# Queries and keys turned by VectorE and a DRAM bounce in place of TensorE

## What was changed

VectorE turns 32x32 blocks of the scaled q and k of four heads at once (`tq`); SP stores the result to DRAM and loads it back with the blocks rearranged, so that the head dimension lies on the partitions (`qkT`, in SBUF). ScalarE multiplies q by its scale in place, and copies the high parts of q and k; VectorE subtracts for the low part of q, GpSimd for the low part of k. `turn_qk` goes. The `qkn` tile has two banks in place of four. The raw weights of the shared expert's first layer (`sh_raw`) lie in another place and are loaded after the last projection rather than in step 2, and the last step's order on ScalarE, GpSimd and TensorE is adapted. Some semaphores are merged.

```diff
+            def turn_heads(s, g, first):                      # SP
+                sp.wait_ge(tq_s, 2 * s + g + 1)
+                if not first:
+                    sp.wait_ge(qk_in[g], 64 * s)
+                sp.dma_start(qk_d[g], tq[:, :, :, :].rearrange("p b j c -> p b (j c)")).then_inc(tq_out, 16)
+                sp.wait_ge(tq_out, 32 * s + 16 * g + 16)
+                if not first:
+                    sp.wait_ge(q_lo, 2 * s + g - 1)
+                    sp.wait_ge(k_lo, 2 * s + g - 1)
+                elif g == 1:
+                    sp.wait_ge(wog_s, 2)
+                for b in range(B):
+                    sp.dma_start(qkT[b * R:(b + 1) * R, 1 - g, :, :, :, :].rearrange("p a j h c -> p a (j h c)"),
+                                 qk_d[g, :, b, :].rearrange("(a r) n -> r a n", a=B)).then_inc(qk_in[g], 16)
...
-                if not middle and s == 2:
-                    sp.wait_ge(wog_s, 1)
-                    sp.dma_start(sh_raw[:, :, :], w13T[E, :, :].rearrange("(c p) n -> p c n", p=P)).then_inc(sh_in, 16)
+                if proj_on:
+                    for g in range(2):
+                        turn_heads(s, g, first=(not middle and s == 0))
...
             sp.wait_ge(ss_s, 4 * NT)
+            sp.dma_start(sh_raw[:, :, :], w13T[E, :, :].rearrange("(c p) n -> p c n", p=P)).then_inc(sh_in, 16)
...
+            def keys_low(u, g, upar):                         # POOL
+                heads = slice(g * HPG, (g + 1) * HPG)
+                pool.wait_ge(qk_hi, 6 * u + 3 * g + 3)
+                pool.tensor_tensor(by_block(kTl[:, upar, heads, :]), turned_heads(g, 1),
+                                   by_block(kTh[:, upar, heads, :]).bitcast(F32), ALU.subtract).then_inc(k_lo, 1)
...
                 power(4 * s, first=(not middle and s == 0))
+                if attn_on:
+                    keys_low(s - 1, 0, 1 - par)
+                    keys_low(s - 1, 1, 1 - par)
...
             def heads_T(u, g, par, middle):                   # ACT
-                act.wait_ge(tr_s, 4 * u + 2 * g + 1)
+                act.wait_ge(qk_in[g], 64 * (u + 1))
...
-                act.activation(qTh[:, g * HPG:(g + 1) * HPG, :], psT[0][:, :], ACT.Copy, scale=qks[:, 0:1])\
+                q = qkT[:, 1 - g, :, 0, :, :].rearrange("p a h c -> p a (h c)")
+                act.activation(q, q, ACT.Copy, scale=qks[:, 0:1]).then_inc(qk_hi, 1)
+                act.wait_ge(qk_hi, 6 * u + 3 * g + 1)
+                act.activation(by_block(qTh[:, g * HPG:(g + 1) * HPG, :]), turned_heads(g, 0), ACT.Copy)\
                    .then_inc(qk_hi, 1)
...
-                act.activation(kTh[:, par, g * HPG:(g + 1) * HPG, :], psT[1][:, :], ACT.Copy).then_inc(qk_hi, 1)
+                act.activation(by_block(kTh[:, par, g * HPG:(g + 1) * HPG, :]), turned_heads(g, 1), ACT.Copy)\
+                   .then_inc(qk_hi, 1)
...
-            def turn_qk(u, g, first):                         # PE
-                for b in range(2):
-                    pe.wait_ge(scaled, 4 * u + 2 * g + b + 1)
...
-                    for h in range(HPG):
-                        mm = pe.transpose(psT[b][:, h * P:(h + 1) * P], qkn[:, 2 * g + b, h * P:(h + 1) * P],
-                                          ident[:, :])
-                    mm.then_inc(tr_s, 1)
...
             def scores(u, g, first):
-                pe.wait_ge(trev, 4 * u + 2 * g + 2)
+                pe.wait_ge(q_lo, 2 * u + g + 1)
+                pe.wait_ge(k_lo, 2 * u + g + 1)
...
                 project(s, "q0", par, first)
-                if attn_on:
-                    turn_qk(u, 0, u_first)
...
                     scores(u, 0, u_first)
-                    turn_qk(u, 1, u_first)
                 project(s, "k0", par, first, s_out=out_on, group=counted)
...
             def scale(s, j, attn_on):                         # DVE
...
-                dve.tensor_tensor(qkn[:, j, :].rearrange("p (h d) -> p h d", d=P),
+                dve.tensor_tensor(qkn[:, j % 2, :].rearrange("p (h d) -> p h d", d=P),
                                   b[:, :].rearrange("p (h d) -> p h d", d=P),
                                   rnorm[:, :].unsqueeze(2).to_broadcast([P, HPG, P]), ALU.mult).then_inc(scaled, 1)
+                if j % 2:
+                    dve.wait_ge(scaled, n + 1)
+                    if attn_on or j >= 2:
+                        dve.wait_ge(tq_out, 32 * s + 16 * (j // 2))
+                    dve.transpose(tq[:, :, :, :].rearrange("p b n c -> p n b c"),
+                                  qkn[:, :, :].rearrange("p j (h b c) -> p (j h) b c", b=B, c=R)).then_inc(tq_s, 1)
...
-            def heads_low(u, g, upar, first):
+            def heads_low(u, g, first):
...
-                dve.scalar_tensor_tensor(out=qTl[:, heads, :].rearrange("p h d -> p (h d)"), in0=psT[0][:, :],
-                                         scalar=qks[:, 0:1], in1=qTh[:, heads, :].rearrange("p h d -> p (h d)").bitcast(F32),
-                                         op0=ALU.mult, op1=ALU.subtract).then_inc(trev, 1)
-                dve.wait_ge(qk_hi, 4 * u + 2 * g + 2)
-                dve.tensor_tensor(kTl[:, upar, heads, :].rearrange("p h d -> p (h d)"), psT[1][:, :],
-                                  kTh[:, upar, heads, :].rearrange("p h d -> p (h d)").bitcast(F32), ALU.subtract)\
-                   .then_inc(trev, 1)
+                dve.tensor_tensor(by_block(qTl[:, heads, :]), turned_heads(g, 0),
+                                  by_block(qTh[:, heads, :]).bitcast(F32), ALU.subtract).then_inc(q_lo, 1)
```

More of the change, by code:

```diff
@@ L55 @@
 RS = 24
+B = 4
+R = P // B
 def block_kernel(nc, x, xT, wqkvT, woT, wo, wgT, bg, qs, ks, gateT, w13T, w2T, out):
@@ L64, in block_kernel @@
     zero_d = nc.dram_tensor("zero_d", [P, D], F32, kind="Internal").ap()
+    qk_d = nc.dram_tensor("qk_d", [2, P, B, 2 * GRP // B], F32, kind="Internal").ap()
     with ExitStack() as ctx:
@@ L121, in block_kernel @@
         sq = sbuf(sa, "sq", [P, GRP])
-        qkn = sbuf(sa, "qkn", [P, 4, GRP])
+        qkn = sbuf(sa, "qkn", [P, 2, GRP])
+        tq = sbuf(sa, "tq", [P, B, 2 * HPG, R])
         se = ExitStack()
@@ L144, in block_kernel @@
         so.close()
-        sh_raw = sbuf(sa, "sh_raw", [P, DC, GRP])
+        qkT = sbuf(sa, "qkT", [P, 2, B, 2, HPG, R])
         xr = sbuf(sa, "xr", [P, 2, DG])
@@ L185, in block_kernel @@
         s1.close()
+        s6 = ExitStack()
+        sbuf(s6, "to_the_last_high_part", [P, E - 1, DC, GRP])
+        sh_raw = sbuf(s6, "sh_raw", [P, DC, GRP])
+        s6.close()
         w13h = sbuf(sb, "w13h", [P, E, DC, GRP], F32R)
@@ L243, in block_kernel @@
         wg_split = sem("wg_split")
-        qks_s = sem("qks_s")
         xt_in = [sem(f"xt_in{i}") for i in range(2)]
@@ L257, in block_kernel @@
         v_s = sem("v_s")
-        tr_s = sem("tr_s")
+        tq_s = sem("tq_s")
+        tq_out = sem("tq_out")
+        qk_in = [sem(f"qk_in{g}") for g in range(2)]
         qk_hi = sem("qk_hi")
-        trev = sem("trev")
+        q_lo = sem("q_lo")
+        k_lo = sem("k_lo")
         sim_s = sem("sim_s")
@@ L274, in block_kernel @@
         res_s = sem("res_s")
-        bn_s = sem("bn_s")
-        mv_s = sem("mv_s")
+        stats_s = sem("stats_s")
         ve_s = sem("ve_s")
@@ L280, in block_kernel @@
         wo_n_in = sem("wo_n_in")
-        gate_sum = sem("gate_sum")
         gate_centred = sem("gate_centred")
@@ L296, in block_kernel @@
         b_const = sem("b_const")
-        blk_s = sem("blk_s")
-        experts_s = sem("experts_s")
+        placed = sem("placed")
         scat = sem("scat")
@@ L405, in taken, with by_block, turned_heads @@
             return (res_s2 if kind(q0) == "sh" else wres_s), row(q, q0) + 1
+        def by_block(heads):
+            return heads.rearrange("p h (a c) -> p h a c", c=R)
+        def turned_heads(g, k):
+            return qkT[:, 1 - g, :, k, :, :].rearrange("p a h c -> p h a c")
         def stored(q, q0):
@@ L508, in store_rows @@
                 sp.dma_start(eo_d[bass.ds(w * P + T, P), :], zero_d).then_inc(zero_out, 16)
+            def turn_heads(s, g, first):
+                sp.wait_ge(tq_s, 2 * s + g + 1)
+                settled(sp)
+                if not first:
+                    sp.wait_ge(qk_in[g], 64 * s)
+                settled(sp)
+                sp.dma_start(qk_d[g], tq[:, :, :, :].rearrange("p b j c -> p b (j c)")).then_inc(tq_out, 16)
+                sp.wait_ge(tq_out, 32 * s + 16 * g + 16)
+                settled(sp)
+                if not first:
+                    sp.wait_ge(q_lo, 2 * s + g - 1)
+                    settled(sp)
+                    sp.wait_ge(k_lo, 2 * s + g - 1)
+                elif g == 1:
+                    sp.wait_ge(wog_s, 2)
+                settled(sp)
+                for b in range(B):
+                    sp.dma_start(qkT[b * R:(b + 1) * R, 1 - g, :, :, :, :].rearrange("p a j h c -> p a (j h c)"),
+                                 qk_d[g, :, b, :].rearrange("(a r) n -> r a n", a=B)).then_inc(qk_in[g], 16)
```

(106 more changed lines are left out.)

## The computation

```python
def attn(x, Wq, Wkv, q_scale, k_scale, Wg, bg, Wo):   # x 4 x 1024 x 512, 8 heads of 128
    q = l2norm(heads(x @ Wq.T)) * q_scale
    k = l2norm(heads((x @ Wkv.T)[..., :inner])) * k_scale
    v = heads((x @ Wkv.T)[..., inner:])
    # blocks of 128 rows; each looks at its own and the previous block
    sim = einsum('bhnid,bhnjd->bhnij', qb * 8.0, look_around(kb))
    attn = softmax(where(mask, sim, finfo.min))
    o = einsum('bhnij,bhnjd->bhnid', attn, look_around(vb))
    return (o * sigmoid(x @ Wg.T + bg)) @ Wo.T
x = layernorm(x + attn(x))
x = layernorm(x + moe(x))    # 8 experts, the best 2 of each token, and one shared expert
```

## Where the time went without the edit

| What | Value |
|---|---|
| Time, median of 3 (lowest to highest) | 1600.77 us (1597.9 to 1603.06) |
| Span of the profiled execution | 1601.2 us |
| Mean granted TensorE clock | 0.992 |
| PE busy | 1564.6 us (98%) |
| DVE busy | 938.9 us (59%) |
| ACT busy | 720.6 us (45%) |
| POOL busy | 680.9 us (43%) |
| q and k turned on PE (L1284), 512 matmuls | 66.5 us busy |

### Profiler output for the unedited kernel

One profiled execution on the slowest core, in us unless ns is written; L12 is line 12 of the kernel. 1 busy time (PEld: TensorE's weight loads), 2 busy tenths in 40 slices (PEclk: granted clock), 3 DMA queues, 4 the chain that ended last, 5 costly groups with the idle time before them and its releaser, 6 DMA issues.

```text
span 1601.2 us, 31929 instructions
## 1 busy us (share of the span) xinstructions
PE 1564.6 (98%) x9650; PEld 1384.2 (86%) x9651; DVE 938.9 (59%) x2563; ACT 720.6 (45%) x1626; POOL 680.9 (43%) x637
## 2 busy tenths in 40 slices
PE   7899999999999999999999999999899999999997
PEld 6899999989999999989999999987678888888886
DVE  5555555655556555665566555668545555555376
ACT  4434333443334433443334333446455555555454
POOL 3323333243333533334324433253355555555376
PEclk9999999999999999999999999999999999999999
DMA  8122111110111111111112111139688888999995
GB/s 289 57 60 64 36 34 34 44 54 33 33 33 59 39 33 33 43 55 33 33 33 60 38 33 33 40 118 242 144 203 224 214 217 218 215 217 216 276 364 198
DMA packets 100960, 176.27 MB, mean 110 GB/s; under 512 B 11742, under 2 KB 28638, under 8 KB 100336
## 3 DMA queue, kind: packets, MB, share of 16 engines
q1 hardware_dynamic: 79360, 134.76, 25.3%
q0 software_dynamic: 20064, 40.86, 14.1%
q10 hardware_dynamic: 1488, 0.04, 0.1%
HBM read 128.04 MB, written 57.02 MB: 116 GB/s over the span
## 4 chain that ended last, share of the span: by engine, by line
PE 88%; DMA 5%; POOL 2%; DVE 2%; issue 2%; SPq 1%; ACT 1%; POOLq 0%; DVEq 0%; ACTq 0%
PE bank L1251 32%; PE bank L1174 14%; PE bank L1349 12%; PE bank L1326 7%; PE bank L1202 6%; PE bank L1300 6%; PE bank L1284 3%; PE bank L1313 3%; PE bank L1150 2%; DMA w_raw<-in_w2T 1%; PE bank L1185 1%; DMA passing<-in_wqkvT 1%; DMA slot_d<-rec_last,slot_last 1%; DMA slot_t<-slot_d,blk_u 1%; DMA bx<-x_d,idxc 1%
## 5 line engine op out<-in xcount | busy, mean ns | idle before, releaser
L1251 PE MATMUL bank<-wh,xh 128*128 128x512 f32 (+2 forms) x896 | 338.3, 378 | 2.4 <-DVE wl L1465 2.4
L1251 PE MATMUL bank<-wl,xh 128*128 128x512 f32 (+2 forms) x896 | 327.6, 366 | 0.0
L1251 PE MATMUL bank<-wh,xl 128*128 128x512 f32 (+2 forms) x896 | 327.1, 365 | 0.0
L737 POOL TENSOR_TENSOR rnorm<-ssmax,nhalf 128x4 f32<-128x4 f32 x128 | 131.8, 1030 | 389.3 <-DVE ssmax L1503 384.0
L1251 PEld LDWEIGHTS bank<-wh,xh 128*128 128x128 f32 x896 | 170.0, 190 | 29.1 <-DVE wl L1465 1.6
L1251 PEld LDWEIGHTS bank<-wh,xl 128*128 128x128 f32 x896 | 169.8, 189 | 28.5
L1251 PEld LDWEIGHTS bank<-wl,xh 128*128 128x128 f32 x896 | 170.0, 190 | 22.6
L923 ACT ACTIVATE sq<-bank 128x512 f32<-128x512 f32 x128 | 75.9, 593 | 169.2 <-PE bank L1251 166.2
L1511 DVE TENSOR_TENSOR qkn<-bank,rnorm 128x512 f32<-128x512 f32 x128 | 88.4, 690 | 107.6 <-POOL rnorm L737 107.6
L1498 DVE TENSOR_REDUCE ssum<-sq 128x4 f32<-128x512 f32 x128 | 87.7, 685 | 104.5 <-ACT sq L923 95.5
L1349 PE MATMUL bank<-woh,oh 128*128 128x256 f32 (+1 forms) x512 | 147.6, 288 | 1.0 <-DVE xr L1573 1.0
(11 more groups left out here) (225 smaller groups left out, 3866.6 us busy)
## 6 DMA issues: line engine op xcount, KB each, us to landing
w_raw<-in_w2T SPq DMA_DIRECT2D x71, 512.0 KB
eo_d<-zero_d SPq DMA_DIRECT2D x36, 256.0 KB, 3.0
xt<-in_xT SPq DMA_DIRECT2D x33, 256.0 KB, 3.1
xr<-in_x SPq DMA_DIRECT2D x32, 256.0 KB, 2.7
x_d<-xr SPq DMA_DIRECT2D x32, 256.0 KB, 2.1
eo_d<-xr SPq DMA_DIRECT2D x32, 256.0 KB, 2.3
w_f<-in_w13T SPq DMA_DIRECT2D x8, 1024.0 KB, 11.4
ga<-eo_d SPq DMA_DIRECT2D x16, 512.0 KB, 5.5
```

Of the source, the lines that this page charges most:

```text
L737: pool.tensor_tensor(rnorm[:, :], ssmax[:, :], nhalf[:, :], ALU.pow).then_inc(rn_s, 1)
L1251: mm = pe.matmul(b[:, 0:n], a[:, par, c, :], wt[:, c, cols], start=(c == 0 and k == 0), stop=(c == DC - 1 and k == 2))
```

## Expected

TensorE was taken to bound the attention stage. From 1600.8 us, 51 saved, 42 returned as waits and 4 lost at attention's end were summed to about 1597 us; range 1567 to 1628 us.

## Measured

Slower: a run takes 0.54% more time than it did.

The kernel became slower: 1607.90 us median of 4 runs (1604.21 to 1609.70) beside 1599.34 us for the kernel before, a ratio of 1.0054 with a 95% interval of 1.0041 to 1.0067. The profiled executions have spans of 1606.8 us (after) and 1601.2 us (before).

What follows compares the result with a forecast made beforehand.

Steps and rivals of the forecast that it cites:

- what is left in the loop: Attention tile loop: of 1.58 us saved a tile about 0.25 us stays after the waits, 8 us in all.
- TensorE saves 0.79 us for each group of transposes, 1.58 us a tile.: TensorE, attention tiles: sixteen transposes leave each of 32 tiles, two groups of 0.79 us, 51 us in all.
- The bounce and ScalarE's copies have most of a tile and do not matter.: Beside TensorE in attention: DRAM bounce and ScalarE's extra copies have most of a tile until the next scores need them.
- A transpose of 128x1024 takes 1.2 us, and v0 then waits 0.9 us, k1 0.4 us.: VectorE's order between scaling of k0 and sums of q1: 1.2 us transpose; TensorE waits 0.4 us before k1, 0.9 before v0.
- The late load of the shared expert's weights costs 2 to 6 us.: Once, at attention's end: 1 MB load bounded at 11.4 us, then 4.6 us low part on GpSimd; 2 to 6 us lost.
- The strongest way to slower: VectorE's transpose takes 2.2 us or waits for GpSimd's 1.9 us product; each v0 starts another 1 us later, 1627 us.

## Looking back

### Why the prediction was wrong

Forecast were 1597 us, faster by 4 us; measured were 1607.9 us, slower by 8.6 us beside the runs of before on the same chip, inside the range of 1567 to 1628 us and on the other side of zero. (The terms as they were written, 1600.8 - 51 + 42 + 4, come to 1595.8 us; the 1597 us take what is left in the loop as 8 us.)

The main cause, stated outright: the change takes 1.6 us of transposes out of each tile of TensorE, and VectorE gives every bit of it back as waits. A tile took 32.78 us before and 32.81 us after. The larger part of the waits, 1.08 us before v0 (the first projection of v, into the bank that q1 leaves), comes from the new 1.25 us transpose of q0 and k0, which stands in VectorE's order just ahead of the sums of q1 that release this bank. With that one instruction moved behind these sums, and nothing else changed, a tile took 31.62 us and the kernel 1573.36 us, 34.5 us less. The other wait, 0.52 us before k1, went when VectorE's masks were put before its row statistics as well, but 0.65 us a tile came in at two other places (1578.21 us).

With the tile loop even, the kernel lost at its two ends: the second values of the first tile came 5.3 us later, and the passage from attention into the experts took 5.0 us longer, because the shared expert's weights are loaded late (without that load and with an earlier first store of turned heads the kernel took 1602.84 us). In the profiled executions 4.6 us came back in the expert stage, which took 515.2 us before and 510.6 us after; TensorE was idle for 14.2 us of it before and for 12.3 us after, and the rest is not traced to a cause.

Point by point:

- *TensorE saves 0.79 us for each group of transposes, 1.58 us a tile.* Right: 1.62 us left each tile, by the starts of the matmuls around them.
- *The bounce and ScalarE's copies have most of a tile and do not matter.* Right for the wait before v0: with the transpose moved, both are still there and the tile is 1.2 us shorter. Wrong in the first tile, where the first scores waited 6.0 us for turned heads, 2.8 us before.
- *A transpose of 128x1024 takes 1.2 us, and v0 then waits 0.9 us, k1 0.4 us.* This is the step that failed in the loop, by the size of its terms: the waits were 1.08 us before v0 and 0.52 us before k1, with 0.10 us more in the scores. The forecast 1.3 us a tile measured 1.7 us, and the 8 us that were to remain of 51 us became none. For v0 the mechanism was right: the transpose took 1.25 us, with a further 0.24 us idle before it. For k1 it was right in part: the chain of masks, exponentials, squares, sums and scaling was said to start with the scores, but it started behind VectorE's row statistics of the output projection; with the masks ahead of these, q1 and k1 together took 5.57 us in place of 6.09 us. An estimate that rests on the difference of two numbers of one size needs both to a tenth.
- *The late load of the shared expert's weights costs 2 to 6 us.* Right in size: 5.0 us, and 5.4 us came back when the load was left out. But the forecast had it come through the low part on GpSimd, and TensorE waited for something else, 4.2 us for the shared expert's first rows, whose loads stood behind that of the weights; the low part was ready 1.8 us before the product began. That the number fits is in part luck.
- *Nothing was forecast for the start.* The second step that failed, a term put at nothing without a reason: the second values of the first tile came 5.3 us later. The first scores came 3.3 us later; the first store of turned heads is issued 1.1 us after 2 MB of weight loads and landed after 8.9 us, where the median is 2.6 us. With the store ahead of these loads the first scores came 1.3 us and the first values 2.2 us earlier, of which 1.6 us were lost again at a lower clock (0.59 and 0.90 in the next two stretches, 1.00 in the kernel after), so that order is a part of the cause. Another 1.4 us came before the first values, where VectorE's transpose of q1 and k1 stands ahead of a low part of the output weights.
- *The strongest way to slower, a transpose of 2.2 us or one that waits for GpSimd's product, 1627 us.* It did not happen: all 64 transposes took 1.245 to 1.247 us, also those that ran beside GpSimd's product of 1.89 us. The kernel got slower by the forecast's own waits, a little longer, and by the ends.
- *The low part of k on GpSimd* was left out of the sum. Nothing speaks against that: with it back on VectorE the kernel took 1607.82 us, though VectorE's work for it then made TensorE wait 0.7 us a tile before the second scores, so that run does not price the term by itself.

The Trainium skill, "VectorE: DVE Perf Modes", section "The three transpose paths", says that VectorE's transpose turns 32x32 blocks only, while TensorE's turns a whole 128x128. The trace agrees, and has the price: behind VectorE's 1.25 us for eight blocks of heads a store (median 2.6 us) and four loads (median 2.9 us each) still have to put the turned blocks in their places, against 0.79 us of TensorE for the same eight.

### What to carry to other kernels

When a bound engine is relieved, ask which engine sets the start of its next group: the saving ends where another engine's chain becomes the limit. New work on a helper belongs into a gap in which that helper waits anyway (here the 1.2 us in which VectorE waits for the norm, worth 34.5 us), not ahead of what the bound engine waits for. And look at the stage's first and last rounds apart from its loop: buffers moved to make room can make a load late, once, and that was more than the loop's balance.

### What the runs showed of the hardware

VectorE's 32x32 transposes of 128x1024 floats are even in time, and GpSimd does not hold them up: 62 of the 64 in the kernel after ran in part beside a GpSimd operation, and their times, by the view of the tile `tq`, are all the same:

```profile
L1559 DVE STREAM_TRANSPOSE tq<-qkn x64: 1245/1245/1247, 26.7 to 1056.1; 128x1024 f32<-128x1024 f32 x64
```

A subtraction with both inputs in SBUF was held up. The low part of q, by tile, in the kernel after, where GpSimd subtracts for k at that time:

```profile
L1569 DVE TENSOR_TENSOR qTl<-qkT,qTh x64: 685/694/1772, 49.4 to 1067.6; 128x512 fp32r<-128x512 f32 x64
```

And in the kernel with the low part of k on VectorE:

```profile
L1564 DVE TENSOR_TENSOR qTl<-qkT,qTh x64: 680/685/693, 49.3 to 1067.1; 128x512 fp32r<-128x512 f32 x64
```

The longest went from 1.77 to 0.69 us; the former lay beside a GpSimd subtraction that began at 1067.6 us. It was not the only one: in the kernel after, the 31 that began while a GpSimd operation ran took 0.72 to 1.77 us, the other 33 took 0.69 us. The Trainium skill, "SBUF — State Buffer", section "Who interferes with whom", says that a VectorE instruction with two SBUF inputs contends with a GpSimd one that reads SBUF, and that one with a single SBUF input outside the two-port modes does not. Both readings agree with it. No wait of TensorE in the kernel after is put down to this subtraction.

After TensorE's idle time at the passage into the experts its clock was lower. The stretch in which it waited 4.2 us, and the last five us of it, by windows of the kernel after (us, TensorE's busy time, mean granted clock, DMA share, GB/s):

```profile
1068.00:1080.00 12.00, 7.75 (x51) 0.74 0.76 224
1075.00:1080.00 5.00, 4.24 (x21) 0.50 0.42 116
```

A granted clock of 0.50 is 1.2 GHz, 1.00 is 2.4 GHz; the second scores there took 2.71 us, and 1.53 us in the loop. Idle time did not bring it about each time: after the same wait of 2.6 us before the first values the clock was 1.00 in the kernel after and 0.59 in the one with the earlier first store of turned heads and without the late load.
